# A state space layer's prologue: absolute values on VectorE tile by tile, GpSimd's first product behind the first half of the step sizes, the second projection's matmuls between those of the first

## The chip, the cores and the metric

One core of a Trainium2 chip runs the whole program. The metric is the device time of one execution in microseconds. Engines in the profile: PE is TensorE's matmul side and PEld its weight loads, DVE is VectorE, ACT is ScalarE, POOL is GpSimd, SP is SyncE, which issues DMAs here.

## The reference

The program is a two-layer decoder on a residual of 4 sequences x 512 tokens x 512 channels, all in float32 where it concerns us. Six blocks follow one another: time mixing, attention to a small memory, a quantised feed-forward block, a state space (Mamba) layer, attention with context, and a mixture of experts. The change lies in the fourth:

```
proj = einsum('blh,eh->bel', x, Win)                # first projection: 1024 channels hs, 1024 gate
hs, gate = proj[:, :DI], proj[:, DI:]               # DI = 1024
hs = silu(causal_conv_4_taps(hs) + bconv)
ssm_p = einsum('bdl,pd->blp', hs, Wx)               # second projection: 128 + 16 + 16 outputs
dt_in, Bm, Cm = ssm_p[..., :R], ssm_p[..., R:R + N], ssm_p[..., R + N:]   # R = 128, N = 16
dt = softplus(einsum('blr,dr->bld', dt_in, Wdt) + bdt)                    # step sizes
dA = exp(A * dt) ; dBu = (dt * Bm) * hs
h[t] = dA[t] * h[t-1] + dBu[t] ; y[t] = sum_n h[t] * Cm[t]                # 16 states per channel
out = (y + hs * D) * silu(gate) @ Wout.T
```

softplus(z) is computed as max(z, 0) + ln(1 + exp(-|z|)).

## The kernel before

The layer is the function `mamba`. It works through 4 sequences ("batches") one after another. Channels lie on the 128 partitions in 8 tiles (DC = 8), the 512 tokens (T) along the free dimension. Each engine has its own hand-written program, and the engines meet in semaphores; the order of the work on an engine is the order of the code.

A batch has a **prologue** and a **main loop**.

In the prologue TensorE makes the first projection, 8 tiles of 4 matmuls (L1339), each tile in a bank of PSUM. VectorE takes each tile through the four taps of the convolution (L1460, L1463), ScalarE through Silu (L1290). Then TensorE makes the second projection (L1366): eight matmuls with 32 output rows (B and C, "bc") and then eight with 128 output rows ("dt_in"), each over the 8 tiles of `hs`. ScalarE moves both results to SBUF (L1294). SyncE stores bc to DRAM (L1182) and loads it again broadcast to all partitions, 8 DMAs of 1 MB (L1186). TensorE multiplies dt_in into 8 tiles (L1372), and ScalarE adds the bias (L1297). Softplus follows in two halves of 4 tiles: Abs (L1300), Exp (L1303), Ln (L1306) on ScalarE, in the two halves `soft[0]` and `soft[1]` of the buffer `mb_ring`, and max and add on VectorE (L1472), which signals `dt_ready` once for each half.

In the main loop 64 units of two states each go through: GpSimd makes `u` = dt * hs once for each tile (L1240) and `u` * B for two units at once (L1249), into one of three pairs of slots of `mb_ring`; ScalarE makes exp(A * dt) (L1314); VectorE scans (L1428); VectorE (L1434) or GpSimd (L1258) multiplies by C; TensorE sums over the states with an identity matrix (L1397). Before its first scan VectorE waits for all of the broadcast B and C. GpSimd's first product of a batch waits for both halves of dt.

Of the kernel before, what the change touches and what calls it, by code (L numbers as in the profile page):

```python
# [13 lines left out]
ALU = mybir.AluOpType  # L14
ACT = mybir.ActivationFunctionType
# [1051 lines left out]
DI, NS, RK, KC = 1024, 16, 128, 4  # L1067
DC = DI // P
# [19 lines left out]
def mamba(nc, ps, ident, eps, x_in, x_out, dram):  # L1088


    with ExitStack() as ctx:
# [6 lines left out]
        w_x = st.sb("w_x", [P, DC, RK + 2 * NS])  # L1098
# [5 lines left out]
        hs = st.sb("hs", [P, DC, T])  # L1104
# [3 lines left out]
        dt = st.sb("dt", [P, DC, T])  # L1108
        u = st.sb("u", [P, 2, T])
        x = st.sb("x", [P, 2, H])  # L1110
        dt_in, bc = u[:, 0, :], u[0:2 * NS, 1, :]
        soft = [ring[:, 2 * g:2 * g + 2, :, :].rearrange("p s n t -> p (s n) t") for g in range(2)]
# [4 lines left out]
        w_in_in, w_x_in, w_out_in = [st.sem(f"w_in_in{s}") for s in range(WP)], st.sem("w_x_in"), st.sem("w_out_in")  # L1117
        rows_in = st.sem("rows_in")
        a_exp, a_ready = st.sem("a_exp"), st.sem("a_ready")
        hs_psum, conv_done, hs_ready = st.sem("hs_psum"), st.sem("conv_done"), st.sem("hs_ready")  # L1120
# [3 lines left out]
        ssm_psum = st.sem("ssm_psum")  # L1124
        ssm_moved = st.sem("ssm_moved")
        dt_psum = st.sem("dt_psum")
        dt_z = st.sem("dt_z")
# [107 lines left out]
        @block.gpsimd  # L1235
        def _(pool):
            def batch(b):
                def times_hs(d):
                    pool.wait_ge(dt_ready, 1 + 2 * b + 2)
                    pool.tensor_tensor(u[:, d % 2, :], dt[:, d, :], hs[:, d, :], ALU.mult).then_inc(u_ready, 1)  # L1240

                def times_b(q):
                    d, g = q // 4, q % 4
                    if d == 0:
                        pool.wait_ge(bcs_in[g], 1 + 32 * (b + 1))
                    pool.wait_ge(u_ready, 1 + DC * b + d + 1)
                    pool.wait_ge(summed, 1 + NU * b + max(2 * q + 2 - SLOTS, 0))
                    s = 2 * q % SLOTS
                    pool.tensor_tensor(ring[:, s:s + 2, :, :].rearrange("p s n t -> p (s n) t"),  # L1249
                                       u[:, d % 2, :].rearrange("p (a t) -> p a t", a=1).to_broadcast([P, 4, T]),  # L1250
                                       bcs[:, 4 * g:4 * g + 4, :], ALU.mult).then_inc(db_ready, 1)

                def times_c(q):
                    for k in (2 * q, 2 * q + 1):
                        if k % PU in POOL_UNITS:
                            n = NS + 2 * (k % PU)
                            pool.wait_ge(scanned, 1 + NU * b + k + 1)
                            pool.tensor_tensor(slot(k), slot(k), bcs[:, n:n + 2, :], ALU.mult).then_inc(weighted_p, 1)  # L1258

                pool.wait_ge(bcs_in[0], 1 + 32 * (b + 1))  # L1260
                times_hs(0)
                for q in range(NU // 2):
                    times_b(q)
                    if q % 4 == 2 and q // 4 + 1 < DC:
                        times_hs(q // 4 + 1)
                    if q:
                        times_c(q - 1)
                times_c(NU // 2 - 1)
                pool.wait_ge(gate_ready, 1 + 2 * b + 1)
                pool.wait_ge(y_read, 1 + DC * b + 4)  # L1270
                pool.tensor_tensor(gate(b, 0, 4), gate(b, 0, 4), hs[:, 0:4, :], ALU.mult).then_inc(yg_p, 1)

            for b in range(B):
                batch(b)

        @block.scalar
        def _(act):
            act.wait_ge(col_in, 17)
            act.activation(neg_a[:, :, :], col[:, :, KC + 3:], ACT.Exp).then_inc(a_exp, 1)
            ln.scalar_sd(act, 0)  # L1280
            ln.scalar_move(act, 0)

            def take_gate(b, d):
                act.wait_ge(gate_psum, 1 + DC * b + d + 1)
                act.activation(gate(b, d), ps[:, (d + 1) % 2, :], ACT.Copy).then_inc(gate_moved, 1)

            for b in range(B):
                for c in range(DC):
                    act.wait_ge(conv_done, 1 + DC * b + c + 1)
                    act.activation(hs[:, c, :], hs[:, c, :], ACT.Silu, bias=bconv[:, c:c + 1]).then_inc(hs_ready, 1)  # L1290
                act.wait_ge(scanned, 1 + NU * b)
                for k, (src, dst) in enumerate(((ps[0:2 * NS, 2, :], bc), (ps[:, 3, :], dt_in))):
                    act.wait_ge(ssm_psum, 1 + 2 * b + k + 1)
                    act.activation(dst, src, ACT.Copy).then_inc(ssm_moved, 1)  # L1294
                for d in range(DC):
                    act.wait_ge(dt_psum, 1 + DC * b + d + 1)
                    act.activation(dt[:, d, :], ps[:, 6 + d % 2, :], ACT.Identity, bias=bdt[:, d:d + 1]).then_inc(dt_z, 1)  # L1297
                for g in range(2):
                    act.wait_ge(dt_z, 1 + DC * b + 4 * (g + 1))
                    act.activation(soft[g], dt[:, 4 * g:4 * g + 4, :], ACT.Abs).then_inc(dt_abs, 1)  # L1300
                for g in range(2):
                    act.wait_ge(dt_abs, 1 + 2 * b + g + 1)
                    act.activation(soft[g], soft[g], ACT.Exp, scale=-1.0).then_inc(dt_e, 1)  # L1303
                for g in range(2):
                    act.wait_ge(dt_e, 1 + 2 * b + g + 1)
                    act.activation(soft[g], soft[g], ACT.Ln, bias=1.0).then_inc(dt_log, 1)  # L1306
                act.wait_ge(da_cleared, 1 + b + 1)
                act.wait_ge(a_ready, 2)
                for k in range(NU):
                    d, j = k // PU, k % PU  # L1310
                    act.wait_ge(dt_ready, 1 + 2 * b + d // 4 + 1)
                    act.wait_ge(scanned, 1 + NU * b + max(k - 1, 0))
                    for i in range(2):
                        last = act.activation(da(k)[:, i, 1:], dt[:, d, 1:], ACT.Exp,  # L1314
                                              scale=neg_a[:, d, 2 * j + i:2 * j + i + 1])
                    last.then_inc(da_ready, 1)
                    if d and j == 1:
                        take_gate(b, d - 1)
                    if k == NU - 3:
                        take_gate(b, d)  # L1320
                    if d == 6 and j == 2 and b + 1 < B:
                        ln.scalar_sd(act, b + 1)
                for g in range(2):
                    act.wait_ge(gate_moved, 1 + DC * b + DC)
                    act.activation(gate(b, 4 * g, 4), gate(b, 4 * g, 4), ACT.Silu).then_inc(gate_ready, 1)
                if b + 1 < B:
                    ln.scalar_move(act, b + 1)

        @block.tensor
        def _(pe):  # L1330

            def in_projection(b):
                pe.wait_ge(ln.xT_ready, 1 + HC * b + HC)
                for c in range(DC):
                    s, n = piece(b, c)
                    pe.wait_ge(w_in_in[s], n)
                    pe.wait_ge(conv_done, 1 + DC * b + max(c - 5, 0))
                    for h in range(HC):
                        last = pe.matmul(ps[:, 2 + c % 6, :], w_in[:, s, h, :], xT[:, h, :],  # L1339
                                         start=(h == 0), stop=(h == HC - 1))  # L1340
                    last.then_inc(hs_psum, 1)

            def gate_products(b, d, hh):
                s, n = piece(b, DC + d)
# [14 lines left out]

            def batch(b):  # L1360
                in_projection(b)
                pe.wait_ge(hs_ready, 1 + DC * b + DC)
                pe.wait_ge(w_x_in, 33)
                for k, (lo, hi) in enumerate(((RK, RK + 2 * NS), (0, RK))):
                    for c in range(DC):
                        last = pe.matmul(ps[0:hi - lo, 2 + k, :], w_x[:, c, lo:hi], hs[:, c, :],  # L1366
                                         start=(c == 0), stop=(c == DC - 1))
                    last.then_inc(ssm_psum, 1)
                pe.wait_ge(ssm_moved, 1 + 2 * b + 2)
                for d in range(DC):  # L1370
                    pe.wait_ge(dt_z, 1 + DC * b + max(d - 1, 0))
# [41 lines left out]
        def _(dve):  # L1413
# [40 lines left out]
            def batch(b):  # L1454
# [12 lines left out]
                    last.then_inc(conv_done, 1)  # L1467
                dve.wait_ge(ssm_moved, 1 + 2 * b + 2)
                dve.memset(ps[:, 2:6, 0:1], 0.0).then_inc(da_cleared, 1)
                for g in range(2):  # L1470
                    dve.wait_ge(dt_log, 1 + 2 * b + g + 1)
                    dve.scalar_tensor_tensor(dt[:, 4 * g:4 * g + 4, :], dt[:, 4 * g:4 * g + 4, :], 0.0,  # L1472
                                             soft[g], ALU.max, ALU.add).then_inc(dt_ready, 1)
# [1267 lines left out]
```

## Time and profile before

| | |
|---|---|
| median of 3 runs | 5206.32 us (5201.21 to 5211.01) |
| profiled execution, its own time | 5206.59 us |
| its span, first to last instruction | 5204.8 us |
| mean granted TensorE clock | 0.921 of full |
| busy: PE, DVE, ACT, POOL | 4278.0, 2908.2, 1871.0, 1567.6 us |
| the state space layer | from about 1007 to 2285 us of the span |

The shares are means over six blocks with different limits. What matters for this change is read inside the layer, in stretches of time: a row of the timeline gives the start, the duration, the engine, the line and the tiles of one instruction, or of several like ones in a run (xcount), and in brackets how long the engine stood idle before it and what released it. TensorE's clock has two levels, 1.2 and 2.4 GHz; in the profile they read 0.50 and 1.00.

### The profile page before, as it was taken

How to read it: one execution, taken by the hardware profiler on the slowest of the kernel's cores; microseconds unless marked ns; L12 is line 12 of the kernel's file. 1: busy time of each engine (PE TensorE's matmuls, PEld its weight loads, DVE VectorE, ACT ScalarE, POOL GpSimd, SP SyncE). 2: the span in 40 equal slices, each digit the busy share in tenths (PEclk: the TensorE clock that was granted, in tenths of full speed). 3: DMA queues.
4: the chain of work that ended last, by engine and by line, in shares of the span. 5: the costliest groups of instructions: out<-in, count | busy, mean ns of one | idle time of the engine just before them, and what ended most of it. 6: DMA issues, size and time to landing. Idle time of an engine off the chain costs nothing. (4 is left out here: it accounts for less than half of the span.)

```text
span 5204.8 us, 51119 instructions
## 1 busy us (share of the span) xinstructions
PE 4278.0 (82%) x13851; PEld 2177.7 (42%) x13852; DVE 2908.2 (56%) x4202; ACT 1871.0 (36%) x3150; POOL 1567.6 (30%) x1192
## 2 busy tenths in 40 slices
PE   7997634567688777869999998999994689999996
PEld 3443212222233232334544554554553455555553
DVE  7783588569597795946536536545545822222222
ACT  3442356343433443424524524534531012222221
POOL 0100000059394884920000000000000556666663
PEclk9998867789899898989999999999996799999998
DMA  2115201220201102030010010000003068888866
GB/s 98 48 57 184 103 8 41 79 86 8 98 23 48 66 15 88 14 136 9 1 49 9 1 41 17 1 33 17 1 1 146 1 166 191 205 203 201 192 134 160
DMA packets 202705, 386.99 MB, mean 74 GB/s; under 512 B 13856, under 2 KB 82080, under 8 KB 195744
## 3 DMA queue, kind: packets, MB, share of 16 engines
q1 hardware_dynamic: 159520, 284.13, 16.0%
q0 software_dynamic: 43008, 100.69, 9.8%
q8 instruction: 88, 1.44, 0.1%
q14 instruction: 89, 0.73, 0.0%
HBM read 287.25 MB, written 97.52 MB: 74 GB/s over the span
## 5 line engine op out<-in xcount | busy, mean ns | idle before, releaser
L1397 PE MATMUL ps<-mb_ring,ident 128*128 128x512 f32 x1024 | 520.0, 643 | 281.9 <-POOL mb_ring L1258 216.7
L2055 POOL TENSOR_SCALAR rt_at_row<-rt_count,rt_slot_row 128x128 f32<-128x128 f32 x128 | 83.1, 667 | 1851.9 <-DVE rt_entry L2323 1850.5
L1249 POOL TENSOR_TENSOR mb_ring<-mb_u,mb_bcs 128x2048 f32<-128x2048 f32 x128 | 578.5, 4528 | 22.9 <-PE ps L1397 21.9
L2578 PE MATMUL ps<-sp_w_gu,sp_xgT 128*128 x1536 | 529.8, 488 | 2.0 <-SPq L2449 1.4
L1314 ACT ACTIVATE ps<-mb_dt,mb_neg_a 128x511 f32<-128x511 f32 x512 | 329.6, 681 | 436.9 <-DVE ps L1428 347.4
L1397 PEld LDWEIGHTS ps<-mb_ring,ident 128*128 128x128 f32 x1024 | 198.0, 203 | 586.8 <-issue 418.2
L1651 ACT ACTIVATE ca_prob<-ps,ca_ntop,ca_q_scale 128x640 f32<-128x640 f32 (+3 forms) x256 | 267.4, 1044 | 418.1 <-DVE ca_ntop L1861 336.5
L1774 PE MATMUL ps<-ca_pT,ca_v 128*128 128x512 f32 (+3 forms) x1024 | 410.9, 525 | 0.6 <-ACT ca_pT L1662 0.5
L1428 DVE TENSOR_TENSOR_SCAN ps<-ps,mb_ring 128x1024 f32<-128x1024 f32 x160 | 367.4, 2296 | 21.9 <-POOL mb_ring L1249 3.6
L2596 PE MATMUL ps<-sp_w_d,sp_hidT 96*128 x768 | 361.2, 593 | 0.0
L2507 POOL DMA_INDIRECT out_rows<-sp_y,sp_out_idx x192 | 308.1, 1605 | 174.5 <-POOL sp_out_idx L2501 163.1
L2628 DVE TENSOR_TENSOR sp_hid<-ps,sp_act_g 128x192 f32<-128x192 f32 x192 | 68.7, 358 | 500.8 <-ACT sp_act_g L2538 500.8
L2578 PEld LDWEIGHTS ps<-sp_w_gu,sp_xgT 128*128 128x128 f32 x1536 | 278.0, 191 | 157.0 <-issue 5.2
L1857 DVE TENSOR_REDUCE ca_top<-ps 128x1 f32<-128x640 f32 (+3 forms) x256 | 261.4, 1021 | 79.3 <-PE ps L1754 79.1
L2620 DVE TENSOR_SCALAR sp_y<-ps,ex_slot_share 128x512 f32<-128x512 f32 x192 | 144.2, 751 | 258.5 <-PE ps L2596 239.7
L2529 ACT ACTIVATE sp_xgT<-ps 128x512 f32<-128x512 f32 x192 | 114.6, 597 | 472.7 <-PE ps L2567 472.6
L1749 PE MATMUL ps<-ca_kT,ca_qT 128*128 128x512 f32 x512 | 263.7, 597 | 3.9 <-ACT ca_kT L1643 3.9
L1732 PE MATMUL ps<-ca_wq,ca_xT 128*128 128x512 f32 x512 | 233.6, 601 | 13.5 <-issue 11.6
L1764 PE MATMUL ps<-ident,ca_prob 128*128 128x128 f32 x1664 | 225.8, 274 | 22.6 <-DVE ca_prob L1870 22.6
L1764 PEld LDWEIGHTS ps<-ident,ca_prob 128*128 128x128 f32 x1664 | 195.1, 141 | 113.2 <-issue 83.5
L1428 DVE TENSOR_TENSOR_SCAN mb_ring<-ps,mb_ring 128x1024 f32<-128x1024 f32 x96 | 218.7, 2278 | 41.4 <-POOL mb_ring L1249 32.6
L2496 POOL DMA_INDIRECT sp_xg<-xn_rows,sp_idx x192 | 193.6, 1009 | 155.1 <-POOL sp_idx L2492 146.1
(400 smaller groups left out, 7372.0 us busy)
## 6 DMA issues: line engine op xcount, KB each, us to landing
sp_w_gu<-in_guT SPq DMA_DIRECT2D x64, 768.0 KB, 6.6
mb_bcs<-bc_rows SPq DMA_DIRECT2D x32, 1024.0 KB, 11.7
sp_w_d<-in_downT SPq DMA_DIRECT2D x64, 384.0 KB, 8.2
mb_w_in<-in_WinT SPq DMA_DIRECT2D x64, 256.0 KB, 2.6
ctx_kv<-tm_kv SPq DMA_DIRECT2D x32, 256.0 KB, 2.1
sp_parts<-out_rows SPq DMA_DIRECT2D x8, 1024.0 KB, 7.5
tm_x_rows<-in_x SPq DMA_DIRECT2D x4, 1024.0 KB, 5.2
tm_ctxT<-in_ctxT SPq DMA_DIRECT2D x4, 1024.0 KB, 5.8
```

What stands on the lines that cost most here:

```text
L1249: pool.tensor_tensor(ring[:, s:s + 2, :, :].rearrange("p s n t -> p (s n) t"), u[:, d % 2, :].rearrange("p (a t) -> p a t", a=1).to_broadc ...
L1314: last = act.activation(da(k)[:, i, 1:], dt[:, d, 1:], ACT.Exp, scale=neg_a[:, d, 2 * j + i:2 * j + i + 1])
L1397: last = pe.matmul(ps[:, d % 2, :], ident, slot(k)[:, i, :], start=(j == 0 and i == 0), stop=(j == PU - 1 and i == 1))
L1428: dve.tensor_tensor_scan(h, da(k).rearrange("p n t -> p (n t)"), db, 0.0, ALU.mult, ALU.add).then_inc(scanned, 1)
L1651: act.activation(prob[:, k % 2, 0:w], ps[:, 2 * (k % 2):2 * (k % 2) + 2, :].rearrange("p a n -> p (a n)")[:, 0:w], ACT.Exp, bias=ntop[:, k ...
L1749: pe.matmul(ps[:, 2 * (k % 2), :], q, kT[:, h // HG, 0:MEM], start=True, stop=True)
L1764: last = pe.transpose(ps[:, 4 + half, a * P:(a + 1) * P], prob[:, k % 2, m * P:(m + 1) * P], ident)
L1774: last = pe.matmul(ps[:, 6 + h % 2, s0:T], v[:, m, h // HG * DH:(h // HG + 1) * DH], pT[h % 2][:, m, s0:T], start=(m == 0), stop=(m == KT ...
L1857: own.inc(dve.tensor_reduce(top[:, k % 2:k % 2 + 1], ps[:, 2 * (k % 2):2 * (k % 2) + 2, :].rearrange("p a n -> p (a n)")[:, 0:w], AX.X, AL ...
L2507: pool.indirect_dma_start(out_rows[s % ACCS], bass.IndirectOffsetOnAxis(ap=out_idx[s][:, 0:1], axis=0), y[s][:, :], None, compute_op=ALU.a ...
L2578: last = pe.matmul(ps[:, 2 + s % 2, 0:2 * FI], xgT[:, s % 2, c, :], w_gu[:, w * HC + c, :], start=(c == 0), stop=(c == HC - 1))
L2596: last = pe.matmul(ps[:, 6 + s % 2, :], hidT[:, s % 2, a, :], w_d[:, w * 2 + a, :], start=(a == 0), stop=(a == 1))
```

## The change

It does four things. The matmuls of the second projection for tile c - 2 are issued behind those of the first projection for tile c, the last two tiles' behind all of it; bc and dt_in now accumulate side by side in banks 0 and 1 instead of one after the other in banks 2 and 3. The absolute value leaves ScalarE: VectorE makes max(-z, z) of each tile as soon as ScalarE has added its bias. GpSimd's product dt * hs waits for the half of dt in which its tile lies. Its second product of a batch with B waits for both halves, since it writes where `soft[1]` lies.

```diff
             def batch(b):
                 def times_hs(d):
-                    pool.wait_ge(dt_ready, 1 + 2 * b + 2)
+                    pool.wait_ge(dt_ready, 1 + 2 * b + d // 4 + 1)
                     pool.tensor_tensor(u[:, d % 2, :], dt[:, d, :], hs[:, d, :], ALU.mult).then_inc(u_ready, 1)
...
+                    if q == 1:
+                        pool.wait_ge(dt_ready, 1 + 2 * b + 2)
...
-                for k, (src, dst) in enumerate(((ps[0:2 * NS, 2, :], bc), (ps[:, 3, :], dt_in))):
+                for k, (src, dst) in enumerate(((ps[0:2 * NS, 0, :], bc), (ps[:, 1, :], dt_in))):
...
                 for g in range(2):
-                    act.wait_ge(dt_z, 1 + DC * b + 4 * (g + 1))
-                    act.activation(soft[g], dt[:, 4 * g:4 * g + 4, :], ACT.Abs).then_inc(dt_abs, 1)
-                for g in range(2):
-                    act.wait_ge(dt_abs, 1 + 2 * b + g + 1)
+                    act.wait_ge(dt_abs, 1 + DC * b + 4 * (g + 1))
                     act.activation(soft[g], soft[g], ACT.Exp, scale=-1.0).then_inc(dt_e, 1)
...
+                    if c >= 2:
+                        x_products(b, c - 2)
+                for c in (DC - 2, DC - 1):
+                    x_products(b, c)
+
+            def x_products(b, c):
+                if c == 0:
+                    pe.wait_ge(w_x_in, 33)
+                pe.wait_ge(hs_ready, 1 + DC * b + c + 1)
+                for k, (lo, hi) in enumerate(((RK, RK + 2 * NS), (0, RK))):
+                    last = pe.matmul(ps[0:hi - lo, k, :], w_x[:, c, lo:hi], hs[:, c, :],
+                                     start=(c == 0), stop=(c == DC - 1))
+                    if c == DC - 1:
+                        last.then_inc(ssm_psum, 1)
...
                 in_projection(b)
-                pe.wait_ge(hs_ready, 1 + DC * b + DC)
-                pe.wait_ge(w_x_in, 33)
-                for k, (lo, hi) in enumerate(((RK, RK + 2 * NS), (0, RK))):
-                    for c in range(DC):
-                        last = pe.matmul(ps[0:hi - lo, 2 + k, :], w_x[:, c, lo:hi], hs[:, c, :],
-                                         start=(c == 0), stop=(c == DC - 1))
-                    last.then_inc(ssm_psum, 1)
...
                 dve.memset(ps[:, 2:6, 0:1], 0.0).then_inc(da_cleared, 1)
+                for d in range(DC):
+                    dve.wait_ge(dt_z, 1 + DC * b + d + 1)
+                    dve.scalar_tensor_tensor(soft[d // 4][:, d % 4, :], dt[:, d, :], -1.0, dt[:, d, :],
+                                             ALU.mult, ALU.max).then_inc(dt_abs, 1)
```

On TensorE, the start of a batch reads as follows before; `mb_w_in` is the first projection, `mb_w_x` the second, `mb_w_dt` the product that makes the step sizes, `mb_ring` the main loop.

```order
L151 MATMUL ps<-ident,mb_ln_xn 128x128 x16
L1339 MATMUL ps<-mb_xT,mb_w_in 128x512 x32
L1366 MATMUL ps<-mb_hs,mb_w_x 32x512 x8
L1366 MATMUL ps<-mb_hs,mb_w_x 128x512 x8
L1372 MATMUL ps<-mb_u,mb_w_dt 128x512 x8
L1397 MATMUL ps<-mb_ring,ident 128x512 x12
```

And the same place with the change (its lines are numbered anew):

```order
L1338 MATMUL ps<-mb_xT,mb_w_in 128x512 x12
L1351 MATMUL ps<-mb_hs,mb_w_x 32x512
L1351 MATMUL ps<-mb_hs,mb_w_x 128x512
L1338 MATMUL ps<-mb_xT,mb_w_in 128x512 x4
L1351 MATMUL ps<-mb_hs,mb_w_x 32x512
L1351 MATMUL ps<-mb_hs,mb_w_x 128x512
L1338 MATMUL ps<-mb_xT,mb_w_in 128x512 x4
```

The 16 matmuls of the second projection now stand in eight pairs; five pairs are ahead of the first projection's last tile, three behind it.

On ScalarE, from the copies of bc and dt_in (`mb_u`) to the main loop's first exponentials, before:

```order
L1294 ACTIVATE mb_u<-ps 32x512
L1294 ACTIVATE mb_u<-ps 128x512
L1297 ACTIVATE mb_dt<-ps,mb_col 128x512 x8
L1300 ACTIVATE mb_ring<-mb_dt 128x2048 x2
L1303 ACT_TABLE_LOAD
L1303 ACTIVATE mb_ring<-mb_ring 128x2048 x2
L1306 ACT_TABLE_LOAD
L1306 ACTIVATE mb_ring<-mb_ring 128x2048 x2
```

And on VectorE with the change, from the clearing of PSUM columns to the first scan (`ps,mb_ring`):

```order
L1475 MEMSET ps 128x4
L1478 SCALAR_TENSOR_TENSOR mb_ring<-mb_dt 128x512 x8
L1482 SCALAR_TENSOR_TENSOR mb_dt<-mb_dt,mb_ring 128x2048 x2
L1434 SCALAR_TENSOR_TENSOR mb_ring<-ps,mb_ring 128x1024
L1434 SCALAR_TENSOR_TENSOR ps<-ps,mb_ring 128x1024
```

The row `mb_ring<-mb_dt 128x2048 x2` is gone from ScalarE, and VectorE has eight rows of a quarter of its size, ahead of the max and add. The order on GpSimd and SyncE is as it was.

## Rows read from the trace of the kernel before

**Rows 1.** The page's costliest groups, GpSimd's main product: busy us, mean ns | idle before.

```profile
L1249 POOL TENSOR_TENSOR mb_ring<-mb_u,mb_bcs 128x2048 f32<-128x2048 f32 x128 | 578.5, 4528 | 22.9 <-PE ps L1397 21.9
```

**Rows 2.** Busy time by engine, second batch's main loop (columns PE, PEld, DVE, ACT, POOL).

```profile
1402.20:1636.60 234.40, 181.68 (x385) 74.37 (x386) 210.60 (x131) 93.29 (x141) 213.58 (x65) 0.93 0.05 16
```

**Rows 3.** Timeline of TensorE, prologues of batches one, two and four.

```profile
1023.42 27.73 PE L1339 MATMUL ps<-mb_xT,mb_w_in 128*128 128x512 f32 x64 [0.69 <-ACT mb_xT L142]
1055.10 16.64 PE L1366 MATMUL ps<-mb_hs,mb_w_x 128*32 128x512 f32 x32 [3.95 <-ACT mb_hs L1290]
1072.43 7.69 PE L1372 MATMUL ps<-mb_u,mb_w_dt 128*128 128x512 f32 x16 [0.69 <-ACT mb_u L1294]
...
1329.34 27.73 PE L1339 MATMUL ps<-mb_xT,mb_w_in 128*128 128x512 f32 x64 [0.69 <-ACT mb_xT L142]
...
1950.26 27.73 PE L1339 MATMUL ps<-mb_xT,mb_w_in 128*128 128x512 f32 x64 [0.69 <-ACT mb_xT L142]
```

**Rows 4.** Timeline of ScalarE, the same prologues.

```profile
1054.33 0.72 ACT L1290 ACTIVATE mb_hs<-mb_hs,mb_col 128x512 f32<-128x512 f32 x1 [2.71 <-DVE mb_hs L1463]
...
1071.78 0.60 ACT L1294 ACTIVATE mb_u<-ps 128x512 f32<-128x512 f32 x1 [6.41 <-PE ps L1366]
...
1080.16 0.69 ACT L1297 ACTIVATE mb_dt<-ps,mb_col 128x512 f32<-128x512 f32 x1 [0.17 <-PE ps L1372]
1080.75 3.70 ACT L1300 ACTIVATE mb_ring<-mb_dt 128x2048 f32<-128x2048 f32 x2
1084.46 1.28 ACT L1303 ACT_TABLE_LOAD   x1
...
1376.64 0.60 ACT L1294 ACTIVATE mb_u<-ps 128x512 f32<-128x512 f32 x1 [6.42 <-PE ps L1366]
...
1997.72 0.60 ACT L1294 ACTIVATE mb_u<-ps 128x512 f32<-128x512 f32 x1 [6.42 <-PE ps L1366]
```

**Rows 5.** Timeline of VectorE, first prologue.

```profile
1027.16 0.75 DVE L1460 TENSOR_SCALAR mb_hs<-ps,mb_col 128x512 f32<-128x512 f32 x1 [8.25 <-PE ps L1339]
...
1051.19 0.75 DVE L1460 TENSOR_SCALAR mb_hs<-ps,mb_col 128x512 f32<-128x512 f32 x1 [0.33 <-PE ps L1339]
...
1092.72 4.49 DVE L1472 SCALAR_TENSOR_TENSOR mb_dt<-mb_dt,mb_ring 128x2048 f32<-128x2048 f32 x2 [20.20 <-ACT mb_ring L1306]
1103.38 2.29 DVE L1428 TENSOR_TENSOR_SCAN mb_ring<-ps,mb_ring 128x1024 f32<-128x1024 f32 x1 [6.17 <-POOL mb_ring L1249]
```

**Rows 6.** Timeline of GpSimd, first prologue.

```profile
1097.36 1.26 POOL L1240 TENSOR_TENSOR mb_u<-mb_dt,mb_hs 128x512 f32<-128x512 f32 x1 [125.86 <-DVE mb_dt L1472]
1098.76 8.95 POOL L1249 TENSOR_TENSOR mb_ring<-mb_u,mb_bcs 128x2048 f32<-128x2048 f32 x2
```

**Rows 7.** TensorE in stretches: length, busy (records), granted clock, DMA share, GB/s.

```profile
1055.00:1056.00 1.00, 0.90 (x2) 0.50 0.00 0
1072.40:1080.20 7.80, 7.69 (x16) 1.00 1.01 427
```

**Rows 8.** Timeline in the time mixing block, VectorE and GpSimd together.

```profile
344.91 0.75 DVE L366 SCALAR_TENSOR_TENSOR tm_dd<-tm_peak,tm_decay,tm_kk 128x512 f32<-128x512 f32 x1
345.57 2.30 DVE L372 TENSOR_TENSOR_SCAN tm_sbb<-tm_ex 128x512 f32<-128x512 f32 x1
...
345.19 1.60 POOL L255 TENSOR_TENSOR tm_x<-tm_x_rows,tm_xl 128x512 f32<-128x512 f32 x1 [84.61 <-DMA residual<-tm_x]
```

**Rows 9.** Timeline of VectorE in the time mixing block, GpSimd idle.

```profile
290.79 1.22 DVE L372 TENSOR_TENSOR_SCAN tm_sbb<-tm_ex 128x512 f32<-128x512 f32 x1
...
295.61 0.68 DVE L380 SCALAR_TENSOR_TENSOR tm_t<-tm_t,tm_ex 128x512 f32<-128x512 f32 x1
```

**Rows 10.** Timeline of SyncE's DMA queue, second batch.

```profile
1370.25 0.33 SPq L1182 DMA_DIRECT2D bc_rows<-mb_u  x1
1372.66 4.04 SPq L1186 DMA_DIRECT2D mb_bcs<-bc_rows  x8
```

**Rows 11.** The tile mb_bcs in the second batch: its eight DMAs, issue to landing.

```profile
DMA to landing us min/median/max: 4.7/11.7/18.6
```

## The prediction, made before the changed kernel was run

> **What bounds the kernel now.** The change touches only the state space layer, so I read that layer first by stretches, then by the timeline of each engine. In a main loop of 234.4 us GpSimd is busy for 213.6 and VectorE for 210.6 [rows 2]: these two carry the loop, and GpSimd's big product hardly ever stands idle before it starts (22.9 us over 128 of them) [rows 1]. Nothing in the change makes one of their main-loop instructions shorter. A main loop is clocked by its own semaphores alone, so it should keep its length and simply start earlier if its prologue ends earlier.
>
> The prologue is the other half: a chain in which each engine waits for the one before. In the first batch it reads: first projection on TensorE from 1023.42, 27.73 us; 3.95 us idle until the last Silu is done; second projection from 1055.10, 16.64 us; copy of dt_in at 1071.78; eight small products from 1072.43 [rows 3, 4]; the last bias is added at 1080.16, then come Abs at 1080.75 for 3.70 us and a table load at 1084.46, back to back on ScalarE [rows 4]; Exp and Ln follow; VectorE's max and add starts at 1092.72 after 20.20 us idle [rows 5]; GpSimd starts at 1097.36 after 125.86 us idle, and the first scan at 1103.38 waits for GpSimd's product [rows 5, 6]. Every microsecond taken out of this chain is one off the time, four times over, unless something beside it takes its place.
>
> **The second projection between the tiles of the first.** I need the rate of a matmul at full clock. VectorE starts on the first tile at 1027.16 and on the eighth at 1051.19 [rows 5], so a tile of 4 matmuls takes 24.03 / 7 = 3.43 us and one matmul 0.858. (The profile records each of these matmuls as two.) VectorE reaches the first tile 3.74 us after TensorE's start, 0.31 after its 4 matmuls' time: the lag from TensorE to the next engine.
>
> After the change five pairs stand ahead of the last tile, so that tile reaches VectorE at 27.77 + 10 x 0.858 = 36.35 us after the start of the projection (27.77 = 1051.19 - 1023.42). Convolution and Silu take what they took: from 1051.19 to 1055.10, 3.91 us [rows 3, 5]. The last pair can start at 40.26. TensorE itself is done with the other seven pairs at 8 x 3.43 + 14 x 0.858 = 39.5, so it waits some 0.8 us, and the chain through VectorE and ScalarE sets the time. Add two matmuls and the lag: the copy of dt_in starts at 40.26 + 1.72 + 0.31 = 42.29. The copy of bc, which comes first on ScalarE, starts at 41.4 and takes 0.6, so it is out of the way.
>
> Before, that copy of dt_in started at 48.36, 47.30 and 47.46 us in batches one, two and four [rows 3, 4]; batch three I take as like the fourth. The saving is 6.07 + 5.01 + 5.17 + 5.17 = 21.4 us. It is two things: five pairs' work plus one moved into the shadow of the last tile's convolution, and the slow restart. After its 3.95 us of idling TensorE works at 1.2 GHz (0.50) [rows 7]. After 0.7 us idling, ahead of the small products, it was granted 1.00 throughout [rows 3, 7], so I count the new wait of 0.8 us at full clock. If I am wrong there, two matmuls are at half rate: 2 x 0.858 = 1.7 us a batch, 6.9 in all. Zero to 6.9 is the bound, and I take zero.
>
> Is the price of the interleaving itself hidden? The first seven tiles' convolutions need 3.1 us each and now have 5.1 us each, the bank for tile 6 is free long before, and the pair for tile c - 2 is issued some 3 us after its Silu. Nothing there waits.
>
> **Abs off ScalarE.** Between last bias and table load ScalarE now has nothing, and 1084.46 - 1080.75 = 3.71 us go [rows 4]. VectorE's nearest row for the new instruction, of the same kind and size with both inputs in SBUF, is 0.68 us [rows 9]. ScalarE's eight biases come at (1080.16 - 1072.4 - 1.2) / 7, about 0.94 us apart, so VectorE keeps up; its last tile is done some 0.75 us after the last bias, while Exp's first half waits only for the first four tiles and spends 1.28 us on its table load before it starts. VectorE was idle for 20.20 us there [rows 5]: no cost. 4 x 3.71 = 14.8 us.
>
> **GpSimd behind the first half.** VectorE's two halves of max and add take 4.49 us together [rows 5], so the second is 2.2 us. On paper GpSimd starts that much earlier, 4 x 2.2 = 9 us. Its second product with B needs the second half, but comes 1.3 + 4.5 us later, so that new wait is free. Against it speaks a place in another block. GpSimd's product of two SBUF tensors is issued at 345.19 while VectorE works from 344.91 to 345.66 on an instruction with two SBUF inputs, and takes 1.60 us [rows 8] where the same shape takes 1.26 [rows 6]; the 0.34 more is about what VectorE had left. And VectorE's scan at 345.57, two SBUF inputs too, takes 2.30 [rows 8], not 1.22 [rows 9]: 1.08 longer, which is what GpSimd had left. They take turns. Here VectorE's second half (inputs `mb_dt` and `mb_ring`, both in SBUF) starts about 0.1 us before the first ends, and GpSimd hears of the first half only after its end (before, it started 0.15 us behind the second, 1097.21 to 1097.36). VectorE is first, so GpSimd stands until the second half is done. What remains is that it already stands ready: 0.0 to 0.15 us, I take 0.1, 0.4 in all. Bounds: 0 and 9 us.
>
> The Trainium skill, page "SBUF — State Buffer", section "Who interferes with whom", says that a VectorE instruction with two SBUF inputs contends with a GpSimd instruction that reads SBUF, and that the one that issues first holds the shared pair for the whole instruction. By that rule the term is 0.4 us; by an even split of the port it would be some 4, and by no contention 9. The trace agrees, in the 0.34 us above.
>
> **B and C.** bc's last matmul stays near where it was: bc was stored at 1370.25, 40.9 us after the projection's start in batch two [rows 3, 10], and will be at 41.4 + 0.6, 1.1 later. The last of its eight loads was issued by 1376.3 and landed within 18.6 us [rows 10, 11], at 1394.9; with the change 1396.0. VectorE's first scan waits for all of it. That scan started 6.17 us of idling behind the max and add; in the first batch 1103.38 - 1023.42 = 79.96 us after the start, in batch two 1.06 less, by which its copy of dt_in comes sooner: 78.9, that is 1408.2. It moves to 1408.2 - 5.0 - 3.7 - 0.1 = 1399.4. The broadcast keeps 3.4 us in hand, and 1.3 if GpSimd gained its 2.1 too. It costs nothing, but it is what would be late next.
>
> **Sum.** 21.4 + 14.8 + 0.4 = 36.6 us. The profiled execution took 5206.59 for a span of 5204.8, and the median of the runs is 5206.32, 0.3 less: 5206.3 - 36.6 = 5169.7.
>
> **Rivals.**
> *GpSimd gets its head start.* For it: the two halves' signals are apart by 2.2 us, and the contention above is seen in one block only, with other instructions. Against: two instructions there were stretched by just what the other had left. 36.6 - 0.4 + 9.0 = 45.2: 5161.
> *Part of it is lost again.* TensorE's clock falls after the shorter wait (6.9), or the main loop starts in another phase and gives some back, or the broadcast lands late by some microseconds (each one late costs 4). For: the margin of 3.4 us is thin, and the DMA queue is full. Against: four prologues with the same figures to 0.2 us. Some 10 to 20 us less gain: about 5184.
> *No gain.* The main loop would have to absorb the earlier start; no row shows it waiting for anything but its own signals. 5206.
> *Slower.* TensorE runs the interleaved stretch at 1.2 GHz, as it did after idling. Each of the 48 matmuls would cost 0.858 more; at 9.1 us gained a batch the change turns into a loss from 11 such matmuls a batch, and with all 48 it is 41.2 - 9.1 = 32 us a batch, 5335 in all. Against it: the first projection reads 27.73 us in each batch, which is full rate, and the new stretch has less idling, not more.
>
> **Chances.** Forecast 0.66, head start 0.14, part lost 0.13, no gain 0.03, slower 0.04. A difference under 0.2%, 10 us, can hardly be told from none here. The first three are all faster by more than that: 0.93, same 0.03, slower 0.04. The range goes from below the head start's 5161 to the clock's bound and a little of the case of part lost: 5159 to 5183.
>
> **What would show it.** In the changed kernel's profile: the copy of dt_in 42.3 us after the projection's start in all four batches, at clock 1.00; a wait of some 0.8 us on TensorE ahead of the last pair; no ScalarE activation between last bias and table load; eight VectorE instructions of 0.68 us; GpSimd's product dt * hs either starting early with about 3.4 us duration, or late with 1.26; the first scan 9 to 10 us earlier after the projection's start (about 70.1); main loops of unchanged length. I am wrong if the first scan's row names the broadcast as its releaser, if the clock reads 0.50 in the interleaved stretch, or if a main loop is longer than before.

## The result, and the profile after

Five runs of the changed kernel have a median of 5180.09 us (5173.22 to 5184.03), the kernel before beside them 5206.32: a ratio of 0.995, 95% interval 0.9938 to 0.9961, so 20 to 32 us are gone where 36.6 were forecast. Five more runs, beside nine of the kernel before, gave 5174.88 against 5207.67, 0.9936 (0.9923 to 0.995). The profiled execution has a span of 5171.4 us at a mean clock of 0.925, 33.4 less than the span before. Of these, 28.3 lie in the state space layer, as is shown below; 1.4 lie ahead of it (its first projection starts at 1022.00 instead of 1023.42) and 3.7 behind its last main loop, in code that the change does not touch.

TensorE's first prologue, to be held against [rows 3]: the columns are start us, us, engine, line, operation, and in brackets the idle time ahead. A row names the shape of its first matmul only, so `128*32 ... x4` is a pair: one matmul with 32 output rows and one with 128, each recorded as two.

```profile
1022.00 10.57 PE L1338 MATMUL ps<-mb_xT,mb_w_in 128*128 128x512 f32 x24 [0.69 <-ACT mb_xT L142]
1032.50 2.10 PE L1351 MATMUL ps<-mb_hs,mb_w_x 128*32 128x512 f32 x4
1034.44 3.60 PE L1338 MATMUL ps<-mb_xT,mb_w_in 128*128 128x512 f32 x8
1037.96 2.10 PE L1351 MATMUL ps<-mb_hs,mb_w_x 128*32 128x512 f32 x4
1039.90 3.60 PE L1338 MATMUL ps<-mb_xT,mb_w_in 128*128 128x512 f32 x8
...
1059.83 6.16 PE L1351 MATMUL ps<-mb_hs,mb_w_x 128*32 128x512 f32 x12
1066.68 7.70 PE L1378 MATMUL ps<-mb_u,mb_w_dt 128*128 128x512 f32 x16 [0.69 <-ACT mb_u L1296]
```

The reader is to see two things. From one pair to the next (1032.50 to 1037.96) it is 5.46 us, not 3.43 + 1.72 = 5.15. And the last row of the second projection has no bracket: there is no wait ahead of the last pair, TensorE is busy to the end, so it is TensorE that sets the time and not the chain through the last Silu. Its clock is full throughout (columns as in [rows 7]), and it is in the other three prologues too:

```profile
1022.00:1066.00 44.00, 43.99 (x96) 1.00 0.22 69
```

ScalarE, against [rows 4]: copy of dt_in, last bias, table load, with no Abs between.

```profile
1066.03 0.60 ACT L1296 ACTIVATE mb_u<-ps 128x512 f32<-128x512 f32 x1 [0.40 <-PE ps L1351]
...
1074.41 0.69 ACT L1299 ACTIVATE mb_dt<-ps,mb_col 128x512 f32<-128x512 f32 x1 [0.17 <-PE ps L1378]
1075.12 1.28 ACT L1302 ACT_TABLE_LOAD   x1
```

VectorE, against [rows 5]: the last of the eight new instructions, the max and add, the first scan.

```profile
1075.13 0.69 DVE L1478 SCALAR_TENSOR_TENSOR mb_ring<-mb_dt 128x512 f32<-128x512 f32 x1 [0.17 <-ACT mb_dt L1299]
1083.37 4.49 DVE L1482 SCALAR_TENSOR_TENSOR mb_dt<-mb_dt,mb_ring 128x2048 f32<-128x2048 f32 x2 [7.55 <-ACT mb_ring L1305]
1093.75 2.29 DVE L1434 TENSOR_TENSOR_SCAN mb_ring<-ps,mb_ring 128x1024 f32<-128x1024 f32 x1 [5.88 <-POOL mb_ring L1251]
```

GpSimd, against [rows 6]: its first product is issued while VectorE is in its second half, and takes 3.17 us instead of 1.26.

```profile
1085.81 3.17 POOL L1240 TENSOR_TENSOR mb_u<-mb_dt,mb_hs 128x512 f32<-128x512 f32 x1 [115.66 <-DVE mb_dt L1482]
1089.12 8.95 POOL L1251 TENSOR_TENSOR mb_ring<-mb_u,mb_bcs 128x2048 f32<-128x2048 f32 x2
```

Read off in the same way in all four batches, in us after the start of the projection:

| batch | copy of dt_in, before and after | first scan, before and after | main loop (first scan to VectorE's product with the gate, `mb_gates`), before and after |
|---|---|---|---|
| 1 | 48.36, 44.03 | 79.96, 71.75 | 222.77, 221.77 |
| 2 | 47.30, 44.03 | 78.89, 71.75 | 228.27, 228.07 |
| 3 | 47.44, 44.03 | 79.03, 71.75 | 228.35, 228.71 |
| 4 | 47.46, 44.02 | 79.05, 71.74 | 217.32, 219.79 |

The prologues give 8.21 + 7.14 + 7.28 + 7.31 = 29.9 us. The main loops, all four together, take 1.6 us back. That is 28.3 us for the layer.

### The profile page after: what moved, and what is told of

Its sections match the earlier page's. It is cut to its first block and busy times, and to the rows that moved or that the text cites. A ratio compares the mean times of both kernels' runs of the same rounds, so it can differ in the third digit from the quotient of the medians.

```text
span 5171.4 us, 51133 instructions
## 1 busy us (share of the span) xinstructions
PE 4274.2 (83%) x13837; PEld 2168.6 (42%) x13852; DVE 2929.1 (57%) x4234; ACT 1857.2 (36%) x3142; POOL 1576.5 (30%) x1192
```

## The experiments

In the comparisons below "scan at" is the first scan's start after the start of the projection, read from the timeline of each run. With the interleaving it repeats to 0.02 us from batch to batch; without it, it moves by 1.0 to 1.3 us. The runs of one kernel spread over some 10 us and more.

**Each part alone.** Three kernels carry one of the three edits each; their diffs are parts of the one at the top, and only the telling lines are shown.

*The interleaving alone*

```diff
+                    if c >= 2:
+                        x_products(b, c - 2)
...
```

> The interleaving alone; Abs stays on ScalarE and GpSimd waits for both halves. Theory: the three parts add up, and this one moves the copy of dt_in from 47.3 to 48.4 us after the projection's start to 44.03 us in each batch, as it stood with the whole change; first scan 4.3 us sooner in batch one and 3.3 to 3.4 in the others, 14.5 us in all, some 5192. Rival (the parts depend on each other, the other two need the shortened chain): the copy of dt_in elsewhere than 44.0, or the first scan moved by another amount than that copy.

Measured: copy of dt_in at 44.03, 44.03, 44.02, 44.02; scan at 75.63 in batch one and 75.62 in the others, 14.4 us in all. 5194.09 us, ratio 0.9971 (0.996 to 0.9983). The theory held: this part needs neither of the others.

*The absolute values alone*

```diff
-                    act.activation(soft[g], dt[:, 4 * g:4 * g + 4, :], ACT.Abs).then_inc(dt_abs, 1)
...
+                    dve.scalar_tensor_tensor(soft[d // 4][:, d % 4, :], dt[:, d, :], -1.0, dt[:, d, :],
+                                             ALU.mult, ALU.max).then_inc(dt_abs, 1)
```

> The absolute values on VectorE alone. Theory: between the copy of dt_in and the max and add 3.60 us go (17.3 instead of 20.9) in each batch, 14.4 in all, some 5192; the main loops keep their length. Rival: part of the gain of the whole change comes from elsewhere, and this gives under 3 us a batch.

Measured: from the copy of dt_in to the max and add 17.34 us in batch one, down from 20.94, and the same in the others. 5195.11 us, 0.9975 (0.9966 to 0.9985). The 3.60 is as foreseen. What was not: the scans come only 3.46, 3.41, 2.70 and 2.53 sooner, 12.1 in all, since the copy of dt_in stood at 48.33 and 48.51 in batches three and four instead of 47.44 and 47.46. That is the slow restart of TensorE, which this kernel still has: over its second projection the granted clock was 0.84, 0.90, 0.85 and 0.84 in the four batches, where the kernel before had 0.85 in the first and 0.90 in the second and third. The first batch's row:

```profile
1055.27 16.76 PE L1363 MATMUL ps<-mb_hs,mb_w_x 128*32 128x512 f32 x32 [3.95 <-ACT mb_hs L1290]
```

With the second projection as a block the copy stood anywhere between 47.3 and 48.8 us in the traces here; with the interleaving at 44.02 or 44.03 in all of them.

*GpSimd's earlier start alone*

```diff
-                    pool.wait_ge(dt_ready, 1 + 2 * b + 2)
+                    pool.wait_ge(dt_ready, 1 + 2 * b + d // 4 + 1)
...
+                    if q == 1:
+                        pool.wait_ge(dt_ready, 1 + 2 * b + 2)
```

> GpSimd's wait for the first half alone. Port theory: GpSimd's first product of a batch is issued 2.2 us earlier, lasts 3.2 us instead of 1.26, and the first scan comes 0.3 us sooner: 1 us in all, not to be told from no change. Rival (no port is shared there, GpSimd was slow for the DMAs or the clock of the whole change): it lasts 1.3 us, the scan comes 2.2 sooner, 9 us in all.

Measured: GpSimd's first product lasts 3.18 us in each batch, and scan minus copy of dt_in is 31.32 us instead of 31.60. 5204.82 us, 0.9995 (0.9986 to 1.0005): no difference that can be told. Here is the pair that shows it, VectorE's two halves and GpSimd's product behind the first:

```profile
1093.13 4.49 DVE L1474 SCALAR_TENSOR_TENSOR mb_dt<-mb_dt,mb_ring 128x2048 f32<-128x2048 f32 x2 [20.21 <-ACT mb_ring L1308]
```

```profile
1095.57 3.18 POOL L1240 TENSOR_TENSOR mb_u<-mb_dt,mb_hs 128x512 f32<-128x512 f32 x1 [123.62 <-DVE mb_dt L1474]
```

1093.13 + 4.49 = 97.62 is VectorE's end, and GpSimd ends at 98.75, 1.13 later. Its product takes 1.26 alone: it stood for all but the last 0.1 us of VectorE's second half.

The medians of the three parts lie 13.5, 12.4 and 2.7 us below the 5207.54 of the kernel before beside them, 28.6 together. The whole change gave 26.2 in one set of runs and 32.8 in the other, so the parts add up.

**What the interleaving costs TensorE.** The missing 0.31 us a pair had to be found. The pair holds a matmul with 32 output rows between matmuls with 128.

```diff
-                for k, (src, dst) in enumerate(((ps[0:2 * NS, 0, :], bc), (ps[:, 1, :], dt_in))):
+                for k, (src, dst) in enumerate(((ps[RK - 2 * NS:RK, 0, :], bc), (ps[:, 1, :], dt_in))):
...
-                for k, (lo, hi) in enumerate(((RK, RK + 2 * NS), (0, RK))):
+                for k, (lo, hi) in enumerate(((2 * NS, RK + 2 * NS), (0, RK))):
```

> The whole change, but the product for B and C is made with 128 output rows instead of 32 (96 of them are part of dt_in again and unused); the number of matmuls is the same, the output too. Theory (a switch between matmuls of 32 and of 128 output rows costs TensorE about 0.155 us): without switches the pitch of a tile with its pair falls from 5.465 to 5.15 us, TensorE waits some 0.8 us ahead of the last pair, and the copy of dt_in comes at 42.3 instead of 44.0 us: 1.7 us a batch, 7 in all against the changed kernel, some 5173. Rival (alternating between two banks or two moving tensors costs the 0.31 us a pair, whatever the rows): the pitch stays 5.47 and nothing moves.

```profile
1032.02 1.88 PE L1351 MATMUL ps<-mb_hs,mb_w_x 128*128 128x512 f32 x4
1033.74 3.60 PE L1338 MATMUL ps<-mb_xT,mb_w_in 128*128 128x512 f32 x8
1037.17 1.88 PE L1351 MATMUL ps<-mb_hs,mb_w_x 128*128 128x512 f32 x4
...
1057.77 3.60 PE L1351 MATMUL ps<-mb_hs,mb_w_x 128*128 128x512 f32 x8
1061.88 1.98 PE L1351 MATMUL ps<-mb_hs,mb_w_x 128*128 128x512 f32 x4 [0.52 <-ACT mb_hs L1292]
```

Four times the output rows, and it is faster: 1037.17 - 1032.02 = 5.15 us, the last pair waits for Silu, and the copy of dt_in comes at 42.29 in each batch, to the hundredth what the prediction had. Scan at 70.01. 5167.07 us, 0.9922 (0.9906 to 0.9939), some 5173 were expected; its main loops add up to 3.5 us less than the changed kernel's, which was not expected. The banks alternate here as they did, so they are not what costs.

The next takes two tiles at a time, so that matmuls with 32 rows follow each other:

```diff
-                    if c >= 2:
-                        x_products(b, c - 2)
+                    if c >= 3 and c % 2:
+                        x_products(b, (c - 3, c - 2))
...
```

> The whole change, but with the pairs taken two tiles at a time: the two products with 32 output rows one after the other, then the two with 128. Half as many switches, the same matmuls. Theory (the switch costs): two tiles with their four products take 2 x 3.43 + 4 x 0.858 + 0.31 = 10.6 us instead of 10.93. Rival (a matmul with 32 output rows is itself slower by 0.31 us): 10.93 as before. The third, alternating banks: between them.

```profile
1040.69 3.82 PE L1352 MATMUL ps<-mb_hs,mb_w_x 128*32 128x512 f32 x8
1044.34 7.03 PE L1338 MATMUL ps<-mb_xT,mb_w_in 128*128 128x512 f32 x16
1051.30 3.82 PE L1352 MATMUL ps<-mb_hs,mb_w_x 128*32 128x512 f32 x8
```

1051.30 - 1040.69 = 10.61 us for two tiles with their four products; 10.93 if the matmul with 32 rows were itself the slow one. So it is the switch that costs, 0.31 us for one there and back, and not the narrow matmul. The copy of dt_in came at 42.76. (A single run, 5174.82, whose time proves nothing by itself; the pitches and the copy are read inside it.)

**What holds GpSimd.** Ln of the second half goes to four free banks of PSUM, so that VectorE's second max and add has one input in SBUF and one in PSUM. It comes in two instructions of two tiles, and so does VectorE's max and add of that half (left out of the cut).

```diff
-                    act.activation(soft[g], soft[g], ACT.Ln, bias=1.0).then_inc(dt_log, 1)
+                    if g == 0:
+                        act.activation(soft[g], soft[g], ACT.Ln, bias=1.0).then_inc(dt_log, 1)
+                    else:
+                        act.activation(ps[:, 6:8, :], soft[g][:, 0:2, :], ACT.Ln, bias=1.0).then_inc(dt_log, 1)
+                        act.activation(ps[:, 0:2, :], soft[g][:, 2:4, :], ACT.Ln, bias=1.0).then_inc(dt_log, 1)
...
```

> The whole change, but Ln of the second half is written to four free banks of PSUM, so that VectorE's second max and add reads one input from SBUF and one from PSUM (in two instructions of two tiles). Port theory (two SBUF inputs block GpSimd): GpSimd's first product falls from 3.18 to about 1.27 us, and the first scan comes 1.9 us sooner, 69.8 instead of 71.75 us after the projection's start: 7.6 us in all. Rival (GpSimd is held by something else, as its source being written): it still takes about 3.2 us.

```profile
1085.05 2.29 DVE L1486 SCALAR_TENSOR_TENSOR mb_dt<-mb_dt,mb_ring 128x2048 f32<-128x2048 f32 x1 [7.55 <-ACT mb_ring L1306]
1087.26 2.34 DVE L1486 SCALAR_TENSOR_TENSOR mb_dt<-mb_dt,ps 128x1024 f32<-128x1024 f32 x2
```

```profile
1087.49 1.27 POOL L1240 TENSOR_TENSOR mb_u<-mb_dt,mb_hs 128x512 f32<-128x512 f32 x1 [115.55 <-DVE mb_dt L1486]
```

GpSimd works at full pace inside VectorE's second half, from 1087.49 to 1088.76 while VectorE is busy until 1089.60. Scan at 69.85, 1.90 sooner; both numbers as the port theory had them. 5159.57 us, 0.9906 (0.9884 to 0.9928), a gain by the medians above the 7.6 us of the prologues: this kernel's main loops add up to 7.0 less than the changed kernel's (the third reads 223.67 instead of 228.71).

**A table load in a gap.**

```diff
+                act.activation(spare[:, 0:1], spare[:, 0:1], ACT.Exp, scale=-1.0)
                 act.wait_ge(scanned, 1 + NU * b)
...
```

`spare` is a new tile of one element per partition, filled once ahead of the batches. Its exponential stands behind the last Silu, where ScalarE waits for TensorE.

> The whole change, and one exponential of 128 x 1 elements behind the last Silu of a batch, so that the table load for Exp falls where ScalarE waits for TensorE. Theory: the load of 1.28 us between last bias and Exp is gone and the 1.24 us wait ahead of the copy of bc covers only part: the copy of bc comes about 0.3 us later, that of dt_in stays within 0.1, Exp and the first scan come 1.2 us sooner, 4.7 in all. Rival (the biases need another table than Exp): a load stays there and nothing is gained.

```profile
1065.59 1.28 ACT L1295 ACT_TABLE_LOAD   x1
1066.88 0.20 ACT L1295 ACTIVATE mb_spare<-mb_spare 128x1 f32<-128x1 f32 x1
1066.99 0.57 ACT L1299 ACTIVATE mb_u<-ps 32x512 f32<-32x512 f32 x1
1067.80 0.60 ACT L1299 ACTIVATE mb_u<-ps 128x512 f32<-128x512 f32 x1 [0.24 <-PE ps L1354]
...
1076.19 0.69 ACT L1302 ACTIVATE mb_dt<-ps,mb_col 128x512 f32<-128x512 f32 x1 [0.17 <-PE ps L1381]
1076.77 3.70 ACT L1305 ACTIVATE mb_ring<-mb_ring 128x2048 f32<-128x2048 f32 x2
```

Exp follows the last bias directly, the copy of dt_in stays at 44.02, scan at 70.32, 1.43 sooner (1.2 was expected; the 0.1 us by which an activation overlaps the one before it came on top). In the runs it can't be told from the changed kernel: 5178.66 us, 0.9941 (0.992 to 0.9961), beside 0.995 and 0.9936. Its main loops add up to 2.3 us more, which takes back part of the 5.7 us.

**The fastest.** The wide product, Ln of the second half in PSUM and the early table load together with the whole change, and the pairs three tiles behind instead of two, so that fewer of them stand ahead of the first projection's last tile.

```diff
-                    if c >= 2:
-                        x_products(b, c - 2)
-                for c in (DC - 2, DC - 1):
+                    if c >= 3:
+                        x_products(b, c - 3)
+                for c in (DC - 3, DC - 2, DC - 1):
...
```

> All together, aimed at the fastest: the whole change, 128 output rows for B and C, pairs three tiles behind instead of two, Ln of the second half in PSUM, the early table load. Theory: the copy of dt_in at 41.5 us (TensorE's bound 8 x 3.43 + 16 x 0.858 = 41.2, and the lag), the first scan another 1.9 and 1.2 us sooner: 71.75 - 2.5 - 1.9 - 1.2 = 66.1 us after the projection's start, 22 us in all against the changed kernel, some 5158. Rival: the broadcast of B and C, landing about 66.5 us after the projection's start, becomes what the first scan waits for, and 1 us or more of it is lost in each batch.

```profile
1368.66 2.35 DVE L1489 SCALAR_TENSOR_TENSOR mb_dt<-mb_dt,ps 128x1024 f32<-128x1024 f32 x2
1374.93 2.29 DVE L1441 TENSOR_TENSOR_SCAN mb_ring<-ps,mb_ring 128x1024 f32<-128x1024 f32 x1 [3.92 <-POOL mb_ring L1252]
```

```profile
1351.97 4.01 SPq L1187 DMA_DIRECT2D mb_bcs<-bc_rows  x8
```

Copy of dt_in at 41.50, scan at 65.90: 5.85 us a batch and 23.4 in all less prologue than in the changed kernel, the sum of what the parts gave: 2.53 by the earlier copy, 1.90 by PSUM, 1.43 by the table. 5145.7 us, 0.9879 (0.9862 to 0.9896), beside 5210.7 for the kernel before. The first scan still names GpSimd as its releaser, but the last of the eight broadcast DMAs (issued at 1355.4, 18.7 us at the most to landing) is in by about 1374.1, 0.8 us ahead of it. Whoever shortens this chain further meets the broadcast of B and C.

**The same two programs again.**

> The changed kernel once more, nothing edited, to see what differs between two executions of one program. Theory: the prologues repeat to 0.05 us (first scan 71.75 us after the projection's start in each batch), and what spreads the runs over some 10 us lies in main loops and other blocks, with the granted TensorE clock differing where lengths differ; the last main loop then reads 217.3 or 219.8 us by its clock. Rival: the prologues themselves vary.

Measured: scan at 71.75 in all four batches, as expected. The part of my theory on the main loops fell. The four main loops read 221.86, 228.07, 228.71 and 219.79 us, against 221.77, 228.07, 228.71 and 219.79 in the first profile: they belong to the program, not to the execution, and what parts these two executions lies outside this layer. That the spread of the runs lies in the other blocks is not shown: these two executions were only 1.7 us apart. 5174.88 us, 0.9936 (0.9923 to 0.995).

> The fastest version once more beside it, on the same chip: its prologues at 65.9 us, 23.4 us less than the changed kernel's in all; the runs apart by that, and by up to 5 either way for the main loops.

Scan at 65.90 (65.89 in batch four), main loops within 0.1 us of the first time. 5146.75 us, 0.9882 (0.9867 to 0.9898): in this set, where all three ran beside each other, 61 us faster than the kernel before and 28 faster than the changed one.

## Why the prediction was right, and where it was off

The time lay in the range, and each of the three edits took its time where the prediction said. Two steps missed. One term of the sum was sized half as large again as it is, because a cost in it was put at nothing; and one of the prediction's own signs of being wrong came true, a main loop that is longer than before.

- **The second projection, 21.4 us forecast, 14.4 measured.** This is the first step that missed, in the sentence that asked whether the price of the interleaving was hidden and looked for waits only. There were none, but TensorE's own work grew, and TensorE sets the time there, not the chain through VectorE and ScalarE: with bc's 32 output rows between products of 128, the pitch of a tile with its pair is 5.46 us where 5.15 stood in the sum. The copy of dt_in comes at 44.03 and not 42.29, 1.74 us a batch, 7.0 in all. The wide product takes it away to the hundredth, and the paired order takes half the switches away with 10.61 us for two tiles. The forecast wait of 0.8 us ahead of the last pair went the same way: TensorE had no idle time there. It appeared, with 0.52, once the switches were gone.
- **The trace of before had a hint.** In the second batch of the kernel before, ScalarE copies bc as this row says, and dt_in at 1376.64 [rows 4]: 7.00 us for eight matmuls of 0.858, 6.87. One switch lies between the two and could account for the 0.13 more; eight pairs have sixteen.

```profile
1369.64 0.59 ACT L1294 ACTIVATE mb_u<-ps 32x512 f32<-32x512 f32 x1 [8.67 <-PE ps L1366]
```

- **The clock, zero of up to 6.9 us taken.** Right: 1.00 over the whole 44 us. The changed kernel does not test the case that the prediction argued about, a short wait ahead of the last pair, as it has none; the kernel with the wide product does, and after 0.52 us idling its last pair took 1.98 us, at 1.00. The rival in which the interleaved stretch runs at the lower level has nothing for it.
- **Abs, 14.8 forecast, 14.4 measured.** 3.60 us a batch and not 3.71: Abs had overlapped the last bias by 0.1 us (1080.16 + 0.69 against 1080.75), a table load does not. The eight instructions on VectorE took 0.69 us against 0.68 and hid as foreseen.
- **GpSimd's start, 0.4 forecast, 1.1 measured.** The head start was eaten as the time mixing block's rows had said; 0.28 us a batch remain. The Trainium skill, page "SBUF — State Buffer", section "Who interferes with whom", has the instruction that issues first hold the shared pair to its end. The trace agrees but for the last 0.1 us, in which GpSimd's product already ran (it ended 1.13 us after VectorE and takes 1.26). Moving one input to PSUM removed the wait and nothing else.
- **B and C, no cost.** Right. In batch two the last load was issued at 1367.7 and landed within 18.7 us, by 1386.4, and the scan came at 1390.46: 4.1 us in hand where 3.4 were forecast. The fastest version leaves 0.8 of them.
- **Main loops of unchanged length.** Not quite: this is the second step that missed. The fourth is 2.47 us longer in both executions, the first 1.00 shorter. The prediction had a loop clocked by its own semaphores alone; TensorE's granted clock has a part in it. These rows are the fourth loop, of the changed kernel and of the kernel before (columns as in [rows 2]):

```profile
1997.12:2216.91 219.79, 181.39 (x384) 74.19 (x384) 198.96 (x116) 88.80 (x135) 207.62 (x63) 0.94 0.03 10
```

```profile
2029.30:2246.60 217.30, 177.21 (x384) 72.58 (x384) 199.02 (x116) 88.80 (x135) 207.42 (x63) 0.96 0.03 10
```

TensorE was granted 0.94 instead of 0.96 and was busy 4.2 us longer with the same 384 records. The mean does not decide it, as the paired order has 0.94 too and a loop of 217.33. Where the lower level falls does. Up to the 42nd of the 64 scans the two kernels keep step to 0.02 us, and the 43rd comes 2.92 us late. Ahead of it TensorE is granted 0.51 from 2127.12 to 2133.92 while it sums over states, and the gate product behind these sums, the copy of its result on ScalarE and the exponentials behind it come later by as much. The changed kernel:

```profile
2128.19 6.61 PE L1403 MATMUL ps<-mb_ring,ident 128*128 128x512 f32 x8 [3.01 <-POOL mb_ring L1260]
2141.81 2.29 DVE L1434 TENSOR_TENSOR_SCAN mb_ring<-ps,mb_ring 128x1024 f32<-128x1024 f32 x1 [3.27 <-ACT ps L1313]
```

The kernel before, at the same place of its loop, at 1.00 (2159.31 to 2166.11):

```profile
2160.37 3.70 PE L1397 MATMUL ps<-mb_ring,ident 128*128 128x512 f32 x8 [3.01 <-POOL mb_ring L1258]
2171.08 2.29 DVE L1428 TENSOR_TENSOR_SCAN mb_ring<-ps,mb_ring 128x1024 f32<-128x1024 f32 x1 [0.35 <-ACT ps L1314]
```

Of the other kernels run here only the one with the early table load alone reads the lower level in this place (0.50), and its fourth loop takes 219.86 us; in all the others it takes 217.3 to 217.6. No run moved the clock alone, and the first loop's 1.00 us was not followed. Over the kernels run here the four loops' sum moved between 7.0 us less and 2.3 more than the changed kernel's, for edits that touch only the prologue.

14.4 + 14.4 + 1.1 - 1.6 = 28.3 us, where 36.6 were forecast; the intervals of both sets of runs, 20 to 32 and 26 to 40 us, hold it.

## What to carry to other kernels

When a matmul chain is cut up and dealt into another one, count what TensorE pays for changing from few output rows to many and back, not only who waits for whom; a small product can be cheaper padded to the width of its neighbours. A signal sent earlier helps only if the engine that sends it does not go on with an instruction that shuts the receiver out of SBUF: look at what stands behind the signal, and put one of its inputs into PSUM. And after each piece taken from a serial prologue, name the transfer that runs beside it and how many microseconds it still has in hand. Last, a loop that only starts earlier can still change its length by some microseconds, so a gain of that size in a prologue is read in the prologue.

## What the runs showed of the hardware

- Alternating between float32 matmuls (512 columns) of 128 output rows and one of 32 costs 0.31 us for each there and back; with 128 rows throughout it costs nothing (5.15 against 5.46 us a tile).
- VectorE with two SBUF inputs stretched GpSimd's 1.26 us product to 3.18; with one input in PSUM GpSimd took 1.27 during the same VectorE work, and VectorE's two instructions 2.34 us instead of 2.2.
- Copies and bias additions ran under the table that Exp had loaded, without another load.
- Main loop lengths repeated to 0.1 us between two executions of one program, and changed by several microseconds between programs that differ only ahead of them (the third loop read 223.67 to 230.29).
- Four of TensorE's summing matmuls (eight records) took 6.61 us at a granted clock of 0.51 and 3.70 at 1.00; where this fell ahead of a gate product it made the fourth main loop 2.5 us longer.
